# Output norm, routing and experts of the second half in two quarters, with expert chunks in pairs on both partition halves

## The chip, the cores and the metric

The kernel runs on all 8 cores of one Trainium2 chip. Each core takes 4 of the 32 batch rows, 64 time steps each, 256 tokens of width 128; the cores don't communicate. The metric is the device time of the slowest core, in microseconds (us). TensorE multiplies, VectorE, ScalarE and GpSimd do elementwise work, SyncE (SP) issues DMAs. SBUF and PSUM have 128 partitions.

## What is computed

Four residual blocks on x (32, 64, 128), all float32; g are gates, `ctx` a second input of the same shape:

```python
x = x + tanh(g_xattn[0]) * cross_attention(layernorm(x), ctx)   # 16 heads of 64, 64 own keys + 128 memory keys, output weights
x = x + tanh(g_ffn[0]) * ffn(layernorm(x))                      # 3 layers of +-1 weights: 128 -> 512 -> 512 -> 128, relu
x = x + tanh(g_xattn[1]) * recurrence(layernorm(x), ctx)
x = x + tanh(g_ffn[1]) * experts(layernorm(x))

def recurrence(q, c):                  # 64 steps in time
    r = decay * r + c_t * c_t          # per feature
    inp = (q_t * r) @ Wi.T + bi
    gate = sigmoid(inp @ Wg.T + bg)
    state = tanh((gate * state + (1 - gate) * inp) @ A.T + inp @ Bm.T)
    out_t = state @ Wo.T + bo

def experts(h):                        # 32 experts of inner size 64 and a shared one
    s = sigmoid(h @ gate_w.T)          # best 4 of 8 groups of 4, in them the best 8 experts, weights normalised
    return sum_e w[:, e] * ((silu(h @ wg[e].T) * (h @ wu[e].T)) @ wd[e].T) + shared(h)
```

## The kernel before, in words

A core's 256 tokens are two halves by time: half 0 is steps 0 to 31 of its four batch rows (128 tokens), half 1 steps 32 to 63. A half fills the 128 partitions. Every block is written as stages, and each engine's order of stages is written out by hand: `PE_AT`, `ACT_AT`, `DVE_AT`, `POOL_AT` give each stage's instances a slot, `in_order` sorts them, and `run` issues them. An engine works its list strictly in order; semaphores join the engines.

The recurrence is a ring through three engines, once per time step for 4 tokens a core: ScalarE `tanh` writes `state` (L469), VectorE `step` writes `gated` (L656), TensorE `step` multiplies by `half_a` into the PSUM tile `B_Z` (L922). `IN_TILES` lists steps whose matmul is done as two of 64 stationary columns. Between two ring instructions of an engine its list has other stages: the rest of the attention (`tr_p`, `out`, `proj`), the first FFN of half 1 (`L1`, `L2`, `L3`), transposes with no other use than keeping TensorE busy (`warm`, L769), and, from step 33 on, the experts of half 0.

The output part of a half h: `ro` multiplies the half's states by Wo (L931), `res2` on VectorE adds the residual (L597) and takes mean and variance (L506 to L532), `pow2` on GpSimd and `norm2` on VectorE give the reciprocal deviation, `T2` transposes (L865), `xf` writes `x_f` (L661), `logit` multiplies by the routing weights (L936), `sig` takes the exponential on ScalarE (L476), and `rt1` to `rt5` on VectorE choose groups and experts and write `chosen` (L670 to L702). The 2048 expert columns are 8 chunks of 256 (4 experts), the shared expert is a ninth chunk. For a chunk k: `G` and `U` on TensorE (L948, L958; shared L952) fill a bank of `B_GU` (ring of 4 banks), `silu` on ScalarE (L484), `up` on VectorE in two instructions (L712, L715), `weigh` on GpSimd multiplies by `chosen` (L397), `Th` transposes (L969), `evac_h` copies to `h_t` on ScalarE (L492), `dn` adds the down product into `B_DN` (L988; shared L977). `res3` adds the residual (L722), and SP stores the half (L316).

```python
def rows_of_chunk(c):
    return CW if c < NCH else I          # CW = 256, NCH = 8, I = 64
...
nc.tensor.matmul(B_GU[k % RING][:, 0:CW], x_f[:, h, :], expert[:, 0, CW * c:CW * c + CW], start=True, stop=True)
```

A float32 matmul call shows as two MATMUL records, a transpose as one. The attention's `outputs` uses 64 stationary columns at partitions 0 and 64 of PSUM (L842, L847).

In this order the norm of half 1 and everything of its experts stand behind the last step (`ro1` in slot 236 of TensorE, after step 62 in 235). Of half 0, `dn6` to `dn8`, `Th8` and `up8` stand there or just before.

## Time and profile before

| | us |
|---|---|
| three runs | 137.97, 140.88, 138.82; median 138.82 |
| the profiled execution | 138.79 |
| its span on the slowest core (core 0) | 137.3 |
| spans of the eight cores | 137.3, 133.6, 135.3, 135.1, 135.6, 134.7, 135.9, 136.6 |
| busy on core 0: TensorE, VectorE, ScalarE, GpSimd | 124.6, 74.7, 56.3, 42.5 |

The profile is of one execution. Its page gives busy times by engine, the span in 40 slices of 3.43 us, and groups of instructions. PE is TensorE's matmuls, PEld its weight loads, DVE VectorE, ACT ScalarE, POOL GpSimd. PEclk is the granted clock of TensorE, 1.00 for 2.4 GHz and 0.50 for 1.2 GHz. Matmuls are pipelined, so the start of one to the start of the next tells their price better than their durations.

### The profile page before, as it was taken

To read this page: it belongs to the slowest core of one execution; us is meant where nothing else is said; L and a number is where in the kernel's file an instruction comes from. 1 tells how busy PE (TensorE), PEld (TensorE's weight loads), DVE (VectorE), ACT (ScalarE), POOL (GpSimd) and SP (SyncE) were. 2 spreads that over 40 slices of the span, in tenths; PEclk is the share of its full clock that TensorE was granted. 3 is DMA by queue.
4 is the path that set the end of the run, shared out by engine and by line. 5 is a ranking of instruction groups with operands and counts; after the bars stand their busy time and mean duration, and the time that the engine had idled before them with its cause. 6 is when DMAs were issued, how large, how long until landed. Compare 5 with 4: busy or idle time off the path is not lost.

```text
span 137.3 us, 3750 instructions; the slowest of 8 cores (133.6 to 137.3 us)
## 1 busy us (share of the span) xinstructions
PE 124.6 (91%) x1380; PEld 100.5 (73%) x1380; DVE 74.7 (54%) x283; ACT 56.3 (41%) x208; POOL 42.5 (31%) x76
## 2 busy tenths in 40 slices
PE   4989999999879989999899999898989685999993
PEld 4946568788668978887798878665758574888892
DVE  2446677786946578552313254477527423596641
ACT  0425439966565533632231324252546330124560
POOL 2200816787934546330100010101505200215340
PEclk9999999999999999999999999999999955559999
DMA  3999925424676028200000000000000000000000
GB/s 73 235 280 345 304 79 146 84 87 97 122 78 150 23 76 149 88 0 5 0 0 0 5 2 0 0 0 0 2 5 0 0 0 0 5 2 19 0 0 19
DMA packets 4417, 8.51 MB, mean 62 GB/s; under 512 B 624, under 2 KB 1584, under 8 KB 4400
## 3 DMA queue, kind: packets, MB, share of 16 engines
q1 hardware_dynamic: 4400, 8.28, 24.3%
q8 instruction: 11, 0.18, 0.5%
q14 instruction: 6, 0.05, 0.1%
HBM read 8.14 MB, written 0.13 MB: 60 GB/s over the span
## 4 chain that ended last, share of the span: by engine, by line
PE 74%; DMA 8%; DVE 5%; ACT 4%; issue 3%; SPq 3%; DVEq 0%; ACTq 0%
DMA wkq<-in_wkq 8%; PE score_banks L922 7%; PE bank L988 6%; PE bank L922 6%; PE bank L829 5%; PE bank L842 4%; PE score_banks L817 4%; PE bank L769 3%; PE score_banks L948 3%; PE bank L948 3%; PE bank L958 3%; PE score_banks L886 3%; PE bank L858 3%; PE bank L776 3%; PE bank L886 3%
## 5 line engine op out<-in xcount | busy, mean ns | idle before, releaser
L656 DVE SCALAR_TENSOR_TENSOR gated<-gate_th,state 128x4 f32<-128x4 f32 x63 | 11.1, 176 | 29.7 <-ACT state L469 29.2
L336 POOL TENSOR_TENSOR prob<-prob,inv_sum 128x256 f32<-128x256 f32 x32 | 19.3, 625 | 23.6 <-DVE inv_sum L566 23.6
L434 ACT ACTIVATE prob<-score_banks,row_min 128x256 f32<-128x256 f32 x32 | 15.0, 474 | 9.0 <-DVE row_min L562 5.2
L397 POOL TENSOR_TENSOR hid<-gu,chosen 128x256 f32<-128x256 f32 x16 | 9.8, 614 | 26.6 <-DVE gu L715 17.7
L922 PEld LDWEIGHTS score_banks<-gated,half_a 128*128 128x128 f32 (+1 forms) x78 | 9.6, 183 | 9.2 <-DVE gated L656 8.1
L769 PE MATMUL bank<-ident 128*128 128x128 f32 x78 | 14.6, 326 | 1.8 <-POOL ident L322 1.8
L328 POOL TENSOR_TENSOR rstd<-mean_var,minus_half 128x1 f32<-128x1 f32 (+1 forms) x7 | 4.0, 577 | 38.9 <-DVE mean_var L511 38.9
L922 PE MATMUL score_banks<-gated,half_a 128*128 128x4 f32 (+1 forms) x78 | 11.6, 246 | 2.8 <-DVE gated L656 2.6
L469 ACT ACTIVATE state<-score_banks 128x4 f32<-128x4 f32 x32 | 5.7, 178 | 18.6 <-PE score_banks L922 18.5
L469 ACT ACTIVATE state<-bank 128x4 f32<-128x4 f32 x32 | 5.7, 178 | 17.4 <-PE bank L922 17.2
L769 PEld LDWEIGHTS bank<-ident 128*128 128x128 f32 x78 | 10.9, 167 | 1.9 <-issue 1.7
L571 DVE COPY pt<-bank 128x512 f32<-128x512 f32 x16 | 11.0, 687 | 2.1 <-PE bank L829 1.8
L562 DVE TENSOR_REDUCE row_min<-score_banks 128x2 f32<-128x512 f32 x16 | 10.9, 682 | 1.9 <-PE score_banks L821 1.8
L922 PEld LDWEIGHTS bank<-gated,half_a 128*128 128x128 f32 (+1 forms) x82 | 8.2, 162 | 5.0 <-DVE gated L656 3.2
L922 PE MATMUL bank<-gated,half_a 128*128 128x4 f32 (+1 forms) x82 | 10.8, 236 | 0.9 <-DVE gated L656 0.9
L988 PE MATMUL bank<-expert,h_t 128*128 128x128 f32 x64 | 11.3, 311 | 0.0
L829 PE MATMUL bank<-ident,prob 128*128 128x128 f32 x64 | 9.9, 278 | 0.0
L988 PEld LDWEIGHTS bank<-expert,h_t 128*128 128x128 f32 x64 | 9.7, 219 | 0.1
L829 PEld LDWEIGHTS bank<-ident,prob 128*128 128x128 f32 x64 | 7.4, 143 | 0.7
L817 PE MATMUL score_banks<-keys,q_t 64*32 64x128 f32 x256 | 7.2, 281 | 0.4 <-ACT prob L434 0.4
L842 PE MATMUL bank<-pt,mv 128*64 128x128 f32 x64 | 7.0, 296 | 0.3 <-issue 0.2
L858 PE MATMUL bank<-wo,o_t 128*128 128x128 f32 x32 | 5.9, 293 | 1.4 <-issue 1.4
(172 smaller groups left out, 244.1 us busy)
## 6 DMA issues: line engine op xcount, KB each, us to landing
expert<-in_gate_w SPq DMA_DIRECT2D x4, 256.0 KB, 3.4
expert<-in_up_w SPq DMA_DIRECT2D x4, 256.0 KB, 3.8
expert<-in_down_w SPq DMA_DIRECT2D x4, 256.0 KB, 3.9
wv<-in_wv SPq DMA_DIRECT2D x1, 512.0 KB, 6.7
bv_bc<-in_bv SPq DMA_DIRECT2D x1, 512.0 KB, 8.4
mv<-in_mv SPq DMA_DIRECT2D x1, 512.0 KB, 10.5
wkq<-in_wkq SPq DMA_DIRECT2D x1, 512.0 KB, 11.3
wo<-in_wo SPq DMA_DIRECT2D x1, 512.0 KB, 12.3
```

The lines of the kernel that those rows point to most:

```text
L336: nc.gpsimd.tensor_tensor(pb, pb, inv_sum[:, i % 2, q:q + 1].to_broadcast([P, 2 * P]), ALU.mult).wait_op(s_inv, i + 1, GE).then_inc(s_pn, 1)
L434: nc.scalar.activation(prob[:, i % 2, q, :], B_S[i % 2][:, q, 0:2 * P], ACT.Exp, bias=row_min[:, i % 2, q:q + 1], scale=-1.0, accum_out=ro ...
L469: nc.scalar.activation(of_step(state[:, h, :], t), of_step(B_Z[h][:, 0:TH], t), ACT.Tanh).wait_op(s_z, t + 1, GE).then_inc(s_st, 1)
L562: nc.vector.tensor_reduce(row_min[:, i % 2, :], B_S[i % 2][:, :, 0:2 * P], AX.X, ALU.min).wait_op(s_s, i + 1, GE).then_inc(s_mx, 1)
L571: nc.vector.tensor_copy(pt[:, i % 2].rearrange("p q n c -> p (q n c)"), B_T[:]).wait_op(s_t, i + 1, GE).then_inc(s_pt, 1)
L656: nc.vector.scalar_tensor_tensor(out=gated[:, t % 2, :], in0=of_step(gate_th[:, n // SH, :], n), scalar=1.0, in1=of_step(state[:, t // SH, ...
L769: nc.tensor.transpose(idle[:, 0:P], ident[:], ident[:])
L817: nc.tensor.matmul(B_S[i % 2][rows, e, 0:P], q_t[hs, j, h, b], keys[hs, 0, j, :], start=True, stop=True)
L829: mm = nc.tensor.transpose(B_T[:, P * (2 * q + n):P * (2 * q + n) + P], prob[:, i % 2, q, P * n:P * n + P], ident[:]).wait_op(s_pn, NP * i ...
L842: nc.tensor.matmul(B_O[es, 0:TH], mv[:, hs], pt[:, i % 2, e, 0, :], start=True, stop=False)
L922: mm = nc.tensor.matmul(of_step(B_Z[t // SH][cs, 0:TH], t), half_a[:, 0, cs], gated[:, (t - 1) % 2, :], start=False, stop=True, skip_group ...
L988: mm = nc.tensor.matmul(B_DN[:, 0:D], h_t[:, k % RING, P * i:P * i + P], expert[:, 2, P * m:P * m + P], start=m == 0, stop=False).wait_op( ...
```

## The change

The second half is cut into quarters: m = 0 is half 0 as before, m = 1 is steps 32 to 47, m = 2 steps 48 to 63, 64 tokens each. `state`, `inp`, `gate_th`, `drive` and `B_Z` of half 1 are laid out by quarter (quarter, batch row, step), through the order in which tokens of x are given and the access patterns of `evac_o` and `ret`.

- `ro`, `res2`, `pow2`, `norm2`, `T2`, `xf`, `logit`, `sig`, `rt1` to `rt5`, experts, `res3` and the store are done for each m. In a quarter, the 64 tokens stand twice, on partitions 0 to 63 and again on 64 to 127.
- Expert chunks 2c and 2c+1 form a pair: the first on the lower, the second on the upper partitions. Each `G` and `U` of a pair is two matmul calls of 64 stationary columns; each `dn` is four calls of 64; `chosen` is rearranged to `paired` by two instructions in `rt5`. A quarter has 4 pairs and a shared chunk: 19 chunks in all instead of 18.
- `x_q` holds the residual of each quarter on both partition halves. Four DMAs copy it there from `x_tok` once the bias is added (`s_xb1`). `res3` of a quarter is two instructions, the lower and the upper half of `B_DN`.
- `B_GU` is a ring of 3 banks (`RG`); `B_X` gets a bank of its own. The rings in SBUF stay at 4.
- All orders are written anew. `ro1` (quarter 1) stands after step 47, its `G`, `U` up to pair 12 in the slots of steps 51 to 60, `rt51` at VectorE's step 59. `ro2` stands behind step 62. In the front, `exp30`, `exp31` and `out12` come after the first step or tanh; the second FFN layer of half 1 has one piece a step.

```diff
@@ orders, TensorE and VectorE, their ends
-    L2=(..., 128, 130, 131, 133, 135, 137, 139, 140), ... ro=(167, 236), T2=(172, 237), logit=(177, 239),
+    L2=(..., 126, 128, 130, 132, 134, 136, 138, 140), ... ro=(164, 206, 246), T2=(169, 212, 253), logit=(172, 216, 255),
-    res2=(108, 156), norm2=(113, 158), xf=(111, 157), rt1=(116, 159), ... rt5=(128, 163), res3=(167, 174)
+    res2=(108, 140, 168), norm2=(112, 145, 171), xf=(111, 144, 170), rt1=(115, 148, 173), ... rt5=(126, 162, 178), res3=(169, 181, 184)
-IN_TILES = (8, 9, 13, 20, 23, 24, 25, 26, 29, 30, 31, 39, 49, 55, 57, 60, 62)
+IN_TILES = (8, 12, 21, 24, 25, 26, 27, 28, 29, 30, 31, 47)
@@ buffers
-        B_GU = (wide[1][:, 0, :], wide[1][:, 1, :], bank[2], bank[3])
+        B_GU = (wide[1][:, 0, :], bank[2], bank[3])
-        RING = len(B_GU)
-        B_X = wide[0][:, 0, :]
+        RING = 4
+        B_X = wide[1][:, 1, :]
+        NPAIR = NCH // 2
+        FIRST = (0, NC1, NC1 + NPAIR + 1)
+        LAST = (NC1, NC1 + NPAIR + 1, NC1 + 2 * NPAIR + 2)
@@ SP
-                for h in range(NH):
-                    sp.wait_ge(s_r3[h], 1)
-                    sp.dma_start(out[TH * h:TH * h + TH, :], x_tok[:, h, :]).then_inc(s_out, 16)
+                sp.wait_ge(s_xb1, 3)
+                for r in range(2):
+                    for d in range(2):
+                        sp.dma_start(x_q[QT * d:QT * d + QT, r, :], x_tok[QT * r:QT * r + QT, 1, :]).then_inc(s_xq, 16)
+                sp.wait_ge(s_r3[0], 1)
+                sp.dma_start(out[0:TH, :], x_tok[:, 0, :]).then_inc(s_out, 16)
+                for r in range(2):
+                    sp.wait_ge(s_r3[1 + r], 2)
+                    sp.dma_start(out[TH + QT * r:TH + QT * r + QT, :], x_q[0:QT, r, :]).then_inc(s_out, 16)
@@ VectorE, residual2 of a quarter
+                    if m == 1:
+                        dve.wait_ge(s_xq, 16 * 4)
+                    c, xq, bn = column(m), x_q[:, m - 1, :], s_bn[column(m)]
+                    nc.vector.scalar_tensor_tensor(out=xq, in0=B_X[:, 0:D], scalar=gates[:, 1:2], in1=xq, op0=ALU.mult,
+                                                   op1=ALU.add).wait_op(s_ro[m], 1, GE).then_inc(s_r2[m], 1)
@@ VectorE, residual3 of a quarter
+                    for d in range(2):
+                        nc.vector.scalar_tensor_tensor(out=xq, in0=B_DN[QT * d:QT * d + QT, 0:D], scalar=gates[0:QT, 3:4], in1=xq, op0=ALU.mult,
+                                                       op1=ALU.add).wait_op(*((s_dn, LAST[m]), (s_r3[m], 1))[d], GE).then_inc(s_r3[m], 1)
@@ TensorE
+                    for d in range(2):
+                        mm = nc.tensor.matmul(B_X[QT * d:QT * d + QT, 0:D], state[:, 1, QT * (m - 1):QT * m], l1_w[:, WO1, :], start=True,
+                                              stop=True).wait_op(s_st, SH + QS * m, GE)
+                def two_rows(dst, m, weights, c):
+                    for d in range(2):
+                        rows, at = slice(QT * d, QT * d + QT), CW * (2 * c + d)
+                        mm = nc.tensor.matmul(dst[rows], x_f[:, m, rows], weights[:, at:at + CW], start=True, stop=True)
+                    return mm
@@ TensorE, down
-                        m = TPC * c + i
-                        mm = nc.tensor.matmul(B_DN[:, 0:D], h_t[:, k % RING, P * i:P * i + P], expert[:, 2, P * m:P * m + P],
-                                              start=m == 0, stop=False).wait_op(s_hc, k + 1, GE)
+                        for d in range(1 if m == 0 else 2):
+                            rows, n = (slice(0, P), TPC * c + i) if m == 0 else (slice(QT * d, QT * d + QT), TPC * (2 * c + d) + i)
+                            mm = nc.tensor.matmul(B_DN[rows, 0:D], h_t[:, k % RING, P * i + rows.start:P * i + rows.stop],
+                                                  expert[:, 2, P * n:P * n + P], start=c == 0 and i == 0,
+                                                  stop=d == 1 and c == NPAIR - 1 and i == TPC - 1).wait_op(s_hc, k + 1, GE)
```

TensorE's list behind step 62 reads now: G13, ro2, Th9, dn6, dn7, Th10, dn8, Th11, T22, dn9, logit2, G14, U12, G15, U13, G16, Th12, Th13, U14, dn10, dn11, dn12, G17, U15, dn13, Th14, G18, Th15, Th16, dn14, dn15, Th17, Th18, dn16, dn17, dn18 (instances count through all three m; the U of pair k is numbered without the shared chunks). VectorE's: up12, res22, res30, xf2, norm22, up13, rt12, rt22, rt32, rt42, up14, rt52, up15, up16, res31, up17, up18, res32. In the loop TensorE has, in the slots after steps 47 to 61: ro1 U7 dn0; dn1; T21 Th4 G8; logit1 dn2; G9 U8; Th5 G10; U9; dn3; dn4; Th6 G11; dn5; Th7 U10; G12; U11; Th8. VectorE has res21 after its step 48, then up7; xf1 norm21; rt11 at 52; rt21 54; up8; up9; rt31 57; up10; rt41 rt51 59; up11 61.

## Rows read from the trace of the kernel before

**Rows 1.** The list of cores: span and mean granted clock of TensorE.

```profile
core 0: 137.3 us, clock 0.948
core 1: 133.6 us, clock 0.987
```

**Rows 2.** The page's 40 slices: TensorE's busy share in tenths.

```profile
PE   4989999999879989999899999898989685999993
```

**Rows 3.** Windows of core 0: us, busy (x instructions) by engine, PEclk, DMA, GB/s.

```profile
109.40:123.10 13.70, 11.51 (x46) 9.59 (x46) 6.69 (x35) 3.11 (x12) 0.88 (x3) 0.50 0.01 1
106.00:109.00 3.00, 2.01 (x19) 1.47 (x18) 1.50 (x6) 1.19 (x6) 1.23 (x3) 1.00 0.00 0
114.70:137.30 22.60, 18.80 (x101) 16.31 (x101) 12.33 (x46) 7.10 (x20) 6.02 (x11) 0.80 0.02 7
```

**Rows 4.** Timeline of core 0, steps and first weigh: start, us, engine, line, names [idle <-releaser].

```profile
85.58 0.18 ACT L469 ACTIVATE state<-score_banks 128x4 f32<-128x4 f32 x1 [1.25 <-PE score_banks L922]
...
86.81 0.18 ACT L469 ACTIVATE state<-score_banks 128x4 f32<-128x4 f32 x1 [1.05 <-PE score_banks L922]
...
90.30 0.18 ACT L469 ACTIVATE state<-score_banks 128x4 f32<-128x4 f32 x1 [0.31 <-PE score_banks L922]
...
91.49 0.18 ACT L469 ACTIVATE state<-score_banks 128x4 f32<-128x4 f32 x1 [1.01 <-PE score_banks L922]
...
95.60 1.19 POOL L397 TENSOR_TENSOR hid<-gu,chosen 128x256 f32<-128x256 f32 x2 [8.84 <-DVE chosen L702]
...
114.50 0.18 ACT L469 ACTIVATE state<-score_banks 128x4 f32<-128x4 f32 x1 [1.21 <-PE score_banks L922]
```

**Rows 5.** Windows of core 1: the stretch behind its last tanh.

```profile
112.80:133.60 20.80, 16.97 (x101) 15.04 (x101) 12.12 (x46) 7.10 (x20) 6.00 (x11) 0.92 0.03 7
```

**Rows 6.** Timeline of core 0, TensorE from its step 3 to its step 5.

```profile
59.45 0.39 PE L922 MATMUL bank<-gated,half_a 128*128 128x4 f32 x2
...
60.30 0.39 PE L922 MATMUL bank<-gated,half_a 128*128 128x4 f32 x2
60.62 0.44 PE L842 MATMUL bank<-pt,mv 128*64 128x128 f32 x4
60.89 0.40 PE L847 MATMUL bank<-pt,v_own 128*64 128x64 f32 x8
61.22 0.39 PE L922 MATMUL bank<-gated,half_a 128*128 128x4 f32 x2
```

**Rows 7.** Timeline of core 0, chunks in the tail.

```profile
129.10 0.61 POOL L397 TENSOR_TENSOR hid<-gu,chosen 128x256 f32<-128x256 f32 x1 [0.48 <-DVE gu L715]
...
129.16 0.61 PE L988 MATMUL bank<-expert,h_t 128*128 128x128 f32 x4
...
129.61 0.60 PE L958 MATMUL score_banks<-expert,x_f 128*128 128x256 f32 x2
...
129.93 0.42 DVE L712 SCALAR_TENSOR_TENSOR silu<-silu,bank 128x256 f32<-128x256 f32 x1 [0.91 <-ACT silu L484]
130.04 0.38 PE L969 MATMUL score_banks<-ident,hid 128*128 128x128 f32 x2
...
130.26 0.61 PE L988 MATMUL bank<-expert,h_t 128*128 128x128 f32 x4
```

**Rows 8.** The page's DMA issues: names, count, KB, us to landing.

```profile
out_x<-head SPq DMA_DIRECT2D x2, 64.0 KB, 1.5
```

**Rows 9.** Timeline of core 1, residual to transpose behind its last state.

```profile
113.35 0.35 DVE L597 SCALAR_TENSOR_TENSOR head<-score_banks,gates,head 128x128 f32<-128x128 f32 x1 [1.16 <-PE score_banks L931]
...
114.75 0.47 PE L865 MATMUL score_banks<-ident,x_n 128*128 128x128 f32 x1 [1.44 <-DVE x_n L532]
```

**Rows 10.** Timeline of core 0, routing's first and last instruction, the last residual.

```profile
118.92 0.18 DVE L670 TENSOR_SCALAR sgm<-sgm 128x32 f32<-128x32 f32 x1 [0.64 <-ACT sgm L476]
...
121.87 0.30 DVE L702 TENSOR_SCALAR chosen<-chosen,wsum,rstd_sq 128x32 f32<-128x32 f32 x1
...
135.00 0.35 DVE L722 SCALAR_TENSOR_TENSOR head<-bank,gates,head 128x128 f32<-128x128 f32 x1 [2.11 <-PE bank L977]
```

More of the change, by code:

```diff
@@ L59 @@
 PIECES = 4
+QS = 16
+QT = B * QS
+NM = 3
+RG = 3
 INPUTS = {
@@ L934, in logits @@
-                def logits(h):
-                    pe.wait_ge(s_wr2, 1)
-                    nc.tensor.matmul(B_X[:, 0:E], x_f[:, h, :], route_2[:], start=True, stop=True).wait_op(s_xf[h], 1, GE).then_inc(s_lg[h], 1)
+                        nc.tensor.matmul(B_X[:, 0:D], state[:, 0, :], l1_w[:, WO1, :], start=True,
+                                         stop=True).wait_op(s_st, SH, GE).then_inc(s_ro[0], 1)
+                        return
+                    pe.wait_ge(s_sg[m - 1], 1)
+                    for d in range(2):
+                        mm = nc.tensor.matmul(B_X[QT * d:QT * d + QT, 0:D], state[:, 1, QT * (m - 1):QT * m], l1_w[:, WO1, :], start=True,
+                                              stop=True).wait_op(s_st, SH + QS * m, GE)
@@ new lines, in recurrence_out, with third_x, logits @@
+                    mm.then_inc(s_ro[m], 1)
+                def third_x(m):
+                    nc.tensor.transpose(B_X[:, 0:TH], x_n[:, 0 if m == 0 else 2 - m, :], ident[:]).wait_op(
+                        s_xn[column(m)], 5 if m == 0 else 1, GE).then_inc(s_t2[m], 1)
+                def logits(m):
+                    pe.wait_ge(s_wr2, 1)
+                    nc.tensor.matmul(B_X[:, 0:E], x_f[:, m, :], route_2[:], start=True, stop=True).wait_op(s_xf[m], 1, GE).then_inc(s_lg[m], 1)
+                def two_rows(dst, m, weights, c):
+                    for d in range(2):
+                        rows, at = slice(QT * d, QT * d + QT), CW * (2 * c + d)
+                        mm = nc.tensor.matmul(dst[rows], x_f[:, m, rows], weights[:, at:at + CW], start=True, stop=True)
+                    return mm
@@ new lines, in gate_products @@
+                    if is_shared(k):
+                        if m == 0:
+                            pe.wait_ge(s_ws, 16)
+                        nc.tensor.matmul(dst[:, 0:2 * I], x_f[:, m, :], shared_gu[:], start=True, stop=True).then_inc(s_g, 1)
+                    elif m == 0:
+                        nc.tensor.matmul(dst[:, 0:CW], x_f[:, m, :], expert[:, 0, CW * c:CW * c + CW], start=True, stop=True)
+                    else:
+                        two_rows(dst[:, 0:CW], m, expert[:, 0, :], c)
@@ L954, in up_products @@
                 def up_products(k):
[L955 removed]
+                    m, c = chunk_of(k)
+                    dst = B_GU[k % RG][:, CW:2 * CW]
                     if k == 0:
                         pe.wait_ge(s_we[1], 16 * PIECES)
[L958 to L959 removed]
+                    if m == 0:
+                        mm = nc.tensor.matmul(dst, x_f[:, m, :], expert[:, 1, CW * c:CW * c + CW], start=True, stop=True)
+                    else:
+                        mm = two_rows(dst, m, expert[:, 1, :], c)
@@ L1053 @@
     }
-    xs = arr(x).reshape(NCORES, B, NH, SH, D).transpose(0, 1, 3, 2, 4).reshape(NCORES, P, NH * D)
+    halves = arr(x).reshape(NCORES, B, NH, SH, D)
+    second = halves[:, :, 1].reshape(NCORES, B, 2, QS, D).transpose(0, 2, 1, 3, 4).reshape(NCORES, P, D)
+    xs = np.concatenate([halves[:, :, 0].reshape(NCORES, P, D), second], axis=2)
     cs = arr(ctx_1024).reshape(NCORES, T, D)
@@ L1061 @@
     res = run_bass_kernel_spmd(nc, in_maps, core_ids=list(range(NCORES)))
-    ys = np.stack([res.results[c]["out_x"] for c in range(NCORES)]).reshape(NCORES, NH, B, SH, D)
-    return lay(ys.transpose(0, 2, 1, 3, 4)).reshape(B_ALL, S, D)
+    ys = np.stack([res.results[c]["out_x"] for c in range(NCORES)]).reshape(NCORES, NH, P, D)
+    first = ys[:, 0].reshape(NCORES, B, SH, D)
+    second = ys[:, 1].reshape(NCORES, 2, B, QS, D).transpose(0, 2, 1, 3, 4).reshape(NCORES, B, SH, D)
+    return lay(np.stack([first, second], axis=2)).reshape(B_ALL, S, D)
```

284 lines of the change are left out of this document (156 added, 128 removed).

## The prediction

> **What bounds the kernel now.** I read the list of cores first [rows 1]. The slowest core sets the metric, and the eight differ although they run the same program: core 0 takes 137.3 us at a mean granted clock of 0.948, core 1 takes 133.6 at 0.987. The profiled execution took 138.79 us for a span of 137.25, so 1.5 us lie outside the span, and it stands 0.03 from the median of 138.82. My sum is therefore made on core 0 and ends with +1.5.
>
> The page's slices come next: TensorE is busy to nine tenths or more in most of them, and dips only late [rows 2]. So I looked at windows for its clock. On core 0 it is at 1.2 GHz (0.50) from 109.4 to 123.1, and just before that TensorE was busy for only 2.01 of the 3 us from 106 to 109 [rows 3]. With two levels, the mean clocks give the time at the lower one: 2 x 0.052 x 137.3 = 14.3 us on core 0, 2 x 0.013 x 133.6 = 3.5 on core 1 [rows 1]. The spans differ by 3.7 us for 10.8 us more at half clock, 0.34 us lost for each.
>
> The timeline then splits the span in three. Up to the tanh of step 32 at 85.58 there are projections, attention and the first 32 steps. From there to the last tanh, at 114.50, run the other 31 steps of the recurrence, 28.9 us [rows 4]. After it come 22.6 us of tail on core 0 [rows 3] and 20.8 on core 1 [rows 5]: output norm, routing and nine expert chunks of the second half, none of which can begin before the last state, then the store.
>
> A step is a ring ScalarE tanh, VectorE product, TensorE matmul. With one filler of up to some 0.43 us between two of its matmuls it takes 0.85 us (59.45 to 60.30) [rows 6]; with two big ones, "U1 G2", beside the routing's first five VectorE instructions it takes 1.19, and with residual and statistics (res2) on VectorE 1.23 [rows 4]. So a step hides half a microsecond of other work, and what is over that is paid whole. In the tail nothing is hidden: a chunk costs VectorE two instructions of 0.42 us, GpSimd 0.61, and TensorE, from start to start, 0.43 for each of its two projections (129.61 to 130.04), 0.22 for transposes (130.04 to 130.26) and 0.45 for the down products (129.16 to 129.61) [rows 7].
>
> **The change part by part.**
>
> *Chunks on both partition halves.* A quarter is 64 tokens. Its eight chunks are done as four pairs, chunk 2c on partitions 0 to 63 and 2c+1 on 64 to 127, plus the shared one. VectorE, ScalarE and GpSimd thus see 5 chunk instructions instead of 9, each as long as before, since 256 elements a partition stay 256. TensorE has two calls of 64 stationary columns where one of 128 stood. Whether this costs double hangs on the two column halves working at once. The trace has such calls: the attention's L842, four passes of 128 moving columns on 128*64 tiles, is followed 0.27 us later by L847 [rows 6], while four passes of 128 columns on the full array (L988) take 0.45 [rows 7]. So I take pairs as parallel: 0.43 for a pair's G or U, 0.45 for its down products. The bound above is serial, 0.86 and 0.9; below nothing can be gained.
>
> *Changing tile shape.* The quarter's calls are 128*64, the step's matmul stays 128*128. A step with a 64-column filler takes 0.92 (60.30 to 61.22) against 0.85 [rows 6], so both switches cost 0.07. The Trainium skill, TensorEngine Tiling (Array Packing), Key Properties, says that changing the tiling mode drains TensorE; if each switch waited out a pass of some 0.28 us, eight such steps would add about 4 us and give 138. The trace shows a seventh of that.
>
> *Before step 32.* The order changes but the work is the same. Two steps that held two second-layer pieces each now hold one. At 1.19 against 0.85 [rows 4, 6] that is -0.7. The front (attention in another order, two exponentials and an output moved past the first tanh) I cost at nothing, with ±1.5: TensorE is busy nearly throughout [rows 2], so a reordering only shifts its work.
>
> *Steps 33 to 63.* Output norm, routing and the whole first-layer products of quarter 1 (steps 32 to 47) move in here, behind state 47. 31 steps at 0.86 are 26.7. Longer ones, each priced by the excess of a comparable step: res2 of half 0 and of quarter 1, 0.38 each; x_f with the Newton step in one slot, twice, 0.3 each; best_groups twice, 0.34 each; groups_left with best_experts in one slot, 0.5 (1.2 us of VectorE work); rt4 with rt5 in one slot, now two products, 0.45; "ro1 U7 dn0" and "G9 U8" on TensorE, 0.45 each; some nine steps with a transpose and a projection or a 64-column filler, together 0.8. Sum 4.7, so 31.4 us against 28.9 before: +2.4.
>
> *The copy of the residual.* x_q is filled by four 32 KB DMAs on SP after bias1, which GpSimd does behind weigh0. weigh0 starts at 95.60 before [rows 4]; routing is two steps earlier now, so about 93.5, bias1 ends near 94.7, four issues and a landing of 1.5 us [rows 8] give 98. The first reader, res2 of quarter 1, is due near 99.5 in front of a step on VectorE. If the copy were late the ring would stand still, and everything behind it on VectorE; cover 1 to 2 us, cost 0.
>
> *The tail.* Call the end of the last tanh T. Left over: quarter 1's weighing, transposes and down products (its weights are ready only at step 59's slot), and quarter 2. ro2 ends at T+0.35, after an up12 that fits ahead of it. Residual to transpose is 1.4 (113.35 to 114.75) [rows 9]; the transpose would be at T+1.75, but stands behind Th9, dn6, dn7, Th10, dn8, Th11 on TensorE (0.22+0.45+0.45+0.22+0.2+0.22), so at 2.2; x_f ends at 3.05, logits 3.4, exponential 3.75. VectorE has the Newton step and up13 until 4.1. Routing is 3.25 (118.92 to 122.17) [rows 10], up14 is put inside it (0.84): weights at T+8.2. Then up15, up16, up17 (2.5), res3 of quarter 1 in two parts (0.75) and up18 (0.45): T+12.0. Weigh, transpose, copy, down product of the shared chunk: 0.3+0.3+0.3+0.5, T+13.7 with a little of the wait for weigh17. Two residual parts 0.75, then from the end of the last VectorE instruction to the end of the span 1.9 (135.35 to 137.25) [rows 10]: T+16.4. TensorE's own sum is 11.2 us, under VectorE's, so at full clock it isn't the bound. Against 22.6: -6.2. In these 16.4 us VectorE is what is late next, not TensorE.
>
> **Sum:** 137.25 - 0.7 + 2.4 - 6.2 = 132.75, +1.5 = **134.3 us**. Core 1 gives the same by another way: its tail begins 1.9 us earlier (112.8 against 114.7) [rows 3, 5], so its loop took about 27.0, and 133.6 - 0.7 + (31.4 - 27.0) - (20.8 - 16.4) = 132.9. This takes the clock as never low: from step 48 on each step of TensorE has a filler now, where four of the old ones had none, and TensorE has 2 us of work while the last residual runs, where it waited 1.4 before.
>
> **The rivals.**
>
> *The clock falls again.* For it: TensorE's work in the tail is 11.2 of 16.4 us and comes in pieces between T+9 and T+13; before, it fell after a stretch busy to two thirds [rows 3]. Against: core 1 had 3.5 us of it in all [rows 1]. With 8 us of the tail at 1.2 GHz, as on core 0, TensorE does 4 us of its 11.2 in them, becomes the bound and ends 2 to 3 us later: 136.8.
>
> *The loop stretches.* Quarter 1 puts 8 projections, its norm and its routing between steps, and all wait on each other through four in-order queues: one late x_q, x_f or up chunk holds the ring. If each of ten slots loses 0.3 more than I priced: 137.3, no change within what can be told.
>
> *Column halves one after the other* (slower). In fp32 each call is two passes. If the passes of the second half wait for both of the first, the eight projections of quarter 1 add 0.43 each less nothing that a full step could hide, +3.2 in the loop; the tail's TensorE work grows by 8 x 0.43 + 8 x 0.45 = 7.0 to 18.2 us, passes VectorE's and ends 5.3 later: 142.8. It decides from some 7 of these 8.5 us, so nearly all overlap has to be lost. Against it: L842's 0.27 for four passes. The Trainium skill, TensorE: Matmul & The Clock Gate, What overlaps and what doesn't, has matmuls strictly in order, by which only the second and third of four passes could overlap: 0.64 instead of 0.43, about 137. The trace speaks for two rounds, not three.
>
> **How the numbers follow.** Chances: forecast 0.62; clock 0.18; loop 0.12; serial halves 0.08. The likeliest gives 134.3, its own range 132.3 to 136 from the ±1.5 of the front and ±1 of loop and tail. The clock and loop cases reach 138.5. Range 131.5 to 139, which leaves out the serial case and the extremes. Two per cent is about what a measurement here can tell from no change: faster is below 136.04, slower above 141.6. The forecast case and a little of the clock case are faster, less its upper edge: 0.62; serial halves, slower, 0.08; the rest 0.30.
>
> **What would show it.** The last tanh near 116.3 and the end 16.4 us after it; G, U and down calls on 128*64 tiles that start two by two and fill 0.43 us; five up pairs instead of nine behind the last state; PEclk at 9 to the end; no wait of VectorE on a DMA at res2 of quarter 1. I am wrong if the steps after the 48th average over 1.15 us, if routing begins later than T+5, or if the clock is at half in the tail.

## The result and the profile after

The kernel after takes 136.76 us (median of 20 runs, 136.01 to 161.13) beside 139.56 for the kernel before on the same chips (20 runs, 137.84 to 156.84). The ratio is 0.9877 with a 95% interval of [0.9852, 0.9902]: 1.2% faster, where 3.3% was forecast (134.3 of 138.82). This ratio, like every one below, is of the undisturbed runs alone, those within some 1.5% of the fastest of their kernel (18 of 20 after, only 10 of 20 before, whose time scatters more); the medians over all 20 have a ratio of 0.980.

The profiled execution took 138.75 us for a slowest span of 137.2, so 1.5 us lie outside the span, as before. Four rows of its list of cores, to be held against [rows 1]:

```profile
core 0: 135.6 us, clock 0.987
...
core 4: 135.1 us, clock 0.983
...
core 6: 133.6 us, clock 1.000
core 7: 137.2 us, clock 0.983
```

Core 7 waited for attention weights (`wkq`) 19 us into the program, has its first tanh 2 us later than the others, and is left aside. Core 6 never lost the clock. Cores 0 and 4 did, and took 1.5 to 2 us more. In the 18 runs compared, the cores at a mean clock of 1.0 have a mean span of 133.4 us (58 cores), and those at 0.987 have 134.7 (49). Every one of these runs has two to six cores below 0.99, and in 14 of the 18 one of them is the slowest; in the other four the slowest kept the clock and has a span of 135.0 to 135.6.

Windows of core 6, whose columns are those of [rows 3]: from the end of the tanh of step 32 to the end of the last tanh, and from there to the end.

```profile
85.40:116.20 30.80, 29.50 (x190) 20.34 (x188) 22.08 (x107) 13.22 (x56) 8.41 (x15) 1.00 0.02 6
116.20:133.60 17.40, 13.99 (x139) 9.83 (x137) 11.03 (x46) 5.89 (x18) 4.15 (x8) 1.00 0.03 8
```

The loop is longer than before (30.8 against 28.9 on core 0 and 27.15 on core 1) and the tail is shorter (17.4 against 22.6 and 20.8) [rows 3, 5]. In the tail VectorE is busy for 11.0 us instead of 12.1 to 12.3. The five chunk instructions in place of nine are mostly a matter of where the work stands: quarter 1's were moved, not saved.

Windows of core 0: before its last step, behind it, and its whole tail.

```profile
114.00:116.00 2.00, 1.47 (x11) 0.80 (x9) 1.35 (x4) 0.86 (x4) 1.12 (x2) 1.00 0.02 4
116.20:119.50 3.30, 3.30 (x18) 2.77 (x19) 2.02 (x7) 1.02 (x5) 1.57 (x3) 0.55 0.00 0
116.60:135.60 19.00, 15.57 (x139) 11.03 (x137) 11.06 (x46) 5.93 (x18) 4.17 (x9) 0.91 0.03 8
```

TensorE was busy for 1.47 of 2.00 us, then worked at a granted clock of 0.55, that is nearly all at 1.2 GHz, just where nothing hides it. This core's tail is 19.0 us, with the same instructions as the 17.4 of core 6.

Timeline of core 6 behind the last state (start, us, engine, line), with T = 116.20 as the end of the last tanh:

```profile
116.02 0.18 ACT L506 ACTIVATE state<-score_banks 128x4 f32<-128x4 f32 x1
...
118.79 0.27 PE L1007 MATMUL score_banks<-ident,x_n 128*128 128x128 f32 x1
...
120.05 1.08 PE L1018 MATMUL bank<-expert,x_f 128*64 128x256 f32 x8
...
120.48 0.24 DVE L724 TENSOR_SCALAR sgm<-sgm 128x32 f32<-128x32 f32 x1 [0.17 <-ACT sgm L514]
...
120.96 1.03 PE L1018 MATMUL score_banks<-expert,x_f 128*64 128x256 f32 x8
...
124.16 0.61 DVE L763 TENSOR_SCALAR paired<-chosen,wsum,rstd_sq 64x16 f32<-64x16 f32 x2
...
128.18 0.22 DVE L776 TENSOR_TENSOR gu<-silu,score_banks 128x64 f32<-128x64 f32 x1
...
129.24 1.09 PE L1079 MATMUL bank<-expert,h_t 128*64 128x128 f32 x16
...
130.26 0.43 PE L1067 MATMUL bank<-shared_down,h_t 64*64 64x128 f32 x2
130.73 0.73 DVE L789 SCALAR_TENSOR_TENSOR x_q<-bank,gates,x_q 64x128 f32<-64x128 f32 x2 [2.33 <-PE bank L1067]
```

Four things can be read from it: routing's first VectorE instruction at T+4.3, the weights at T+8.6, the last up chunk at T+12.2, and the last residual at T+15.3, followed by 2.1 us of store. A pair's G and U together (8 passes in two column halves) fill the 0.91 us from 120.05 to 120.96, 0.45 for each product, about as one full-width product before (0.43) [rows 7].

### The profile page after: what moved, and what is told of

The parts are those of the page before. It is cut to its first block, busy times and chain, and to the rows that moved or that the text cites. A ratio compares the mean times of both kernels' runs of the same rounds, so it can differ in the third digit from the quotient of the medians.

```text
span 137.2 us, 3935 instructions; the slowest of 8 cores (133.6 to 137.2 us)
## 1 busy us (share of the span) xinstructions
PE 125.3 (91%) x1443; PEld 96.5 (70%) x1443; DVE 82.2 (60%) x317; ACT 57.1 (42%) x211; POOL 43.4 (32%) x78
## 4 chain that ended last, share of the span: by engine, by line
PE 64%; DVE 11%; DMA 10%; issue 6%; SPq 3%; ACT 2%; POOL 1%; DVEq 0%; POOLq 0%
DMA wkq<-in_wkq 10%; PE score_banks L990 6%; PE bank L990 5%; PE bank L897 5%; PE bank L1079 5%; PE score_banks L885 4%; PE bank L910 4%; PE score_banks L954 3%; PE bank L836 3%; PE bank L926 3%; PE bank L843 3%; PE bank L954 3%; PE bank L915 2%; PE score_banks L1058 2%; PE bank L1018 2%
## 5 line engine op out<-in xcount | busy, mean ns | idle before, releaser
L710 DVE SCALAR_TENSOR_TENSOR gated<-gate_th,state 128x4 f32<-128x4 f32 x63 | 11.6, 184 | 22.6 <-ACT state L506 22.2
L361 POOL TENSOR_TENSOR rstd<-mean_var,minus_half 128x1 f32<-128x1 f32 (+1 forms) x8 | 4.6, 572 | 33.8 <-DVE mean_var L548 32.6
L836 PE MATMUL bank<-ident 128*128 128x128 f32 x73 | 13.3, 325 | 1.8 <-POOL ident L355 1.8
L506 ACT ACTIVATE state<-bank 128x4 f32<-128x4 f32 x32 | 5.7, 177 | 18.2 <-PE bank L990 17.4
L506 ACT ACTIVATE state<-score_banks 128x4 f32<-128x4 f32 x32 | 5.7, 177 | 17.4 <-PE score_banks L990 17.0
L836 PEld LDWEIGHTS bank<-ident 128*128 128x128 f32 x73 | 10.1, 167 | 1.9 <-issue 1.8
L1079 PE MATMUL bank<-expert,h_t 128*64 128x128 f32 (+1 forms) x96 | 10.3, 293 | 0.0
L1079 PEld LDWEIGHTS bank<-expert,h_t 128*64 128x64 f32 (+1 forms) x96 | 8.5, 166 | 0.7 <-issue 0.3
L431 POOL TENSOR_TENSOR hid<-gu,paired 128x256 f32<-128x256 f32 x8 | 4.9, 613 | 11.1 <-DVE paired L763 8.3
L431 POOL TENSOR_TENSOR hid<-gu,chosen 128x256 f32<-128x256 f32 x8 | 4.9, 612 | 11.0 <-DVE chosen L759 7.6
## 6 DMA issues: line engine op xcount, KB each, us to landing
wo<-in_wo SPq DMA_DIRECT2D x1, 512.0 KB, 14.5
```

Of the source, the lines that this page charges most:

```text
L506: nc.scalar.activation(of_step(state[:, h, :], t), of_step(B_Z[h][:, 0:TH], t), ACT.Tanh).wait_op(s_z, t + 1, GE).then_inc(s_st, 1)
L710: nc.vector.scalar_tensor_tensor(out=gated[:, t % 2, :], in0=of_step(gate_th[:, n // SH, :], n), scalar=1.0, in1=of_step(state[:, t // SH, ...
L836: nc.tensor.transpose(idle[:, 0:P], ident[:], ident[:])
L1079: mm = nc.tensor.matmul(B_DN[rows, 0:D], h_t[:, k % RING, P * i + rows.start:P * i + rows.stop], expert[:, 2, P * n:P * n + P], start=c == ...
```

## The experiments

Every time below that is split in three is read so: first tanh to the tanh of step 32, from there to the last tanh ("loop"), both from start to start, and from the end of the last tanh to the end of the span ("tail"). A window that begins at the start of the one tanh and ends at the end of the other is 0.18 longer than the loop. The kernel before has 29.6 / 27.15 to 29.5 / 20.8 to 22.7 on its eight cores, the kernel after 29.8 / 30.8 / 17.4, or 18.8 to 19.0 where the clock fell.

**1. The kernel before, kept busy.** Thirty transposes of the identity into PSUM banks that are idle, 16 between late steps and 14 around the last output product. Nothing of the computation changes. Two of the six groups also wait for work beside them (`WARM_WAIT`), which the lines below leave out.

```diff
 PE_AT = dict( ...
-    ... 164, 166, 170, 173))
+    ... 164, 166, 170, 173, 209.5, 222.5, 226.5, 232.5, 235.3, 236.5))
-WARM_AT = (... (3, 3))
+WARM_AT = (... (3, 3), (1, 4), (7, 4), (7, 4), (7, 4), (7, 4), (7, 10))
```

> The kernel before, unchanged but for 30 more keep-busy transposes: four each in the empty slots after steps 49, 55, 57 and 60, four ahead of ro1 and ten behind it, where TensorE waited 1.4 us for the residual. Theory A (the gain of the change is the clock that no longer falls; by itself the new order costs in the loop what it gives back in the tail): the mean clocks rise from about 0.96 to 0.985 or more, the slowest core comes near 134.5 to 135.5 us and the time near 136.5, a ratio of 0.98 to 0.99 to the kernel before, as much as the change itself gave. Theory B (the gain is the shorter tail): the fillers add 0.03 us to each of four steps and nothing is gained, ratio 0.995 to 1.005.

Measured: ratio to the kernel before 0.9678 [0.9623, 0.9734], a gain beyond what even theory A allowed. In three of its six runs one core still had a mean clock of 0.987; the median over all six is 135.7, beside 139.52, a ratio of 0.973. The spans of its cores are 130.6 to 132.5. Windows of its core 6, the slowest: loop, tail, and the stretch that is busy for 2.01 of 3.00 us in [rows 3].

```profile
85.33:112.66 27.33, 26.28 (x177) 19.57 (x178) 14.76 (x74) 11.53 (x50) 5.83 (x10) 1.00 0.00 1
112.66:132.50 19.84, 17.07 (x115) 15.09 (x113) 11.97 (x46) 7.06 (x21) 6.02 (x11) 1.00 0.03 8
106.00:109.00 3.00, 2.89 (x27) 2.23 (x26) 1.53 (x6) 1.01 (x5) 0.97 (x2) 1.00 0.00 0
```

Loop and tail are now 27.15 and 19.85 on all eight cores. The scatter of the kernel before behind step 32 was thus the clock's. And thirty instructions that compute nothing gain more (3.2%, by the medians over all runs 2.7%) than the change does (1.2% and 2.0%).

**2. The kernel after, kept busy.** Seven transposes before the last steps and ahead of the third output product; the first group waits for the routing's exponential (`WARM_WAIT`, left out below).

```diff
-    ... 163, 167, 170))
+    ... 163, 167, 170, 241.5, 243.5, 245.5))
-WARM_AT = (... (3, 3))
+WARM_AT = (... (3, 3), (7, 2), (7, 4), (7, 1))
```

> The changed kernel with seven more keep-busy transposes: two after step 60, four after step 61, one ahead of ro2. In its profile TensorE was busy for 0.66 to 0.76 of the two microseconds there, and on some cores the clock fell 1 to 2 us later. Theory A: no core falls to 1.2 GHz any more, the slowest core goes from about 135.0 to 133.8 and the ratio to the kernel before from 0.988 to 0.979. Theory B (low stretches of the clock come from elsewhere, or cost little): clocks of 0.984 to 0.987 remain on several cores, ratio 0.986 to 0.99.

Measured: 0.9766 [0.9721, 0.9812]; no core below 0.99 in any of its six runs; 29.8 / 30.8 / 17.5. The interval lies apart from that of the kernel after, so the fall behind the last step costs it about 1.1%. At one clock the two kernels can now be compared: 29.6 + 27.15 + 19.85 = 76.6 for the order before and 29.8 + 30.8 + 17.45 = 78.05 for the quarters. The change itself **costs** 1.45 us: +0.2, +3.65, -2.4. All eight cores of each profile agree on this to within 0.1. The times of all runs can't show it, as the one low core in half of the first experiment's runs hides it: medians 135.70 and 135.76.

The +3.65 has two parts, which the tanh of step 48 divides. It stands at 99.89 on core 6 of the first experiment and at 100.48 on core 6 of the kernel after, whose tanh of step 32 starts at 85.23:

```profile
99.89 0.18 ACT L484 ACTIVATE state<-score_banks 128x4 f32<-128x4 f32 x1 [0.67 <-PE score_banks L940]
```

```profile
85.23 0.18 ACT L506 ACTIVATE state<-score_banks 128x4 f32<-128x4 f32 x1 [1.26 <-PE score_banks L990]
...
100.48 0.18 ACT L506 ACTIVATE state<-score_banks 128x4 f32<-128x4 f32 x1 [0.72 <-PE score_banks L990]
```

Up to it the new order takes 15.25 us against 14.56 (85.33 to 99.89), 0.7 more, though nothing of quarter 1's norm or routing runs there yet: this is the new order of half 0's work. From it to the last tanh the new order takes 15.54 against 12.59, 2.95 more.

**3. Quarters' projections twice.** The same products are issued a second time into the same place, which is the load that serial column halves would have put on the projections (the down products are left as they are).

```diff
                     for d in range(2):
                         rows, at = slice(QT * d, QT * d + QT), CW * (2 * c + d)
+                        nc.tensor.matmul(dst[rows], x_f[:, m, rows], weights[:, at:at + CW], start=True, stop=True)
+                    for d in range(2):
+                        rows, at = slice(QT * d, QT * d + QT), CW * (2 * c + d)
                         mm = nc.tensor.matmul(dst[rows], x_f[:, m, rows], weights[:, at:at + CW], start=True, stop=True)
```

> The changed kernel with each G and U of the quarters issued twice (the same products into the same bank, the second starting anew), so their TensorE work is what it would be if the two column halves came one after the other. If the halves run at once, as the profile's 0.455 us from pair to pair says, this adds 0.44 us to each of 16 products: some 0.3 us to each of seven steps and, in the tail, up to 3.5 us less what VectorE hides: span 136 to 139, ratio 1.01 to 1.03. If VectorE bounds the tail as I predicted, only the loop's part shows, ratio 1.00 to 1.01.

Measured: 1.0185 [1.0134, 1.0237]. Windows of core 1, loop and tail:

```profile
84.84:119.10 34.26, 33.05 (x222) 22.81 (x222) 22.61 (x109) 13.36 (x56) 8.41 (x15) 1.00 0.02 5
119.10:139.70 20.60, 17.38 (x170) 12.10 (x169) 11.05 (x45) 5.82 (x17) 4.16 (x8) 1.00 0.03 7
```

The loop grows by 3.3 us and the tail by 3.1 (the first window holds 0.18 more than the loop). The rival's size for the loop (3.2) was right and its premise wrong: in the kernel after the halves do run at once. The tail's 3.1, of the 3.5 that were added there, also shows that TensorE's products lie on its path nearly whole, where I had expected VectorE to hide them.

**4. Steps in the quarters' tile shape.** All steps from 32 on go to the array as two column halves.

```diff
-IN_TILES = (8, 12, 21, 24, 25, 26, 27, 28, 29, 30, 31, 47)
+IN_TILES = (8, 12, 21, 24, 25, 26, 27, 28, 29, 30, 31, 32, 33, ... every step ..., 61, 62)
```

> The changed kernel with the step's matmul in two calls of 64 stationary columns in all steps from the 32nd on (IN_TILES). If changing the tile shape costs about 0.1 to 0.15 us each time TensorE is what a step waits for, the steps beside 64-column projections get 0.1 to 0.2 us shorter (1.17 becomes 1.0, 0.90 becomes 0.80), and those beside full-width fillers stay at 0.85 or reach 0.78: steps 33 to 63 go from 30.8 to 29.5 us and the ratio from 0.988 to 0.980. If the shape change costs nothing, or full-width fillers now pay what the others save: 30.8 and 0.988.

Measured: 0.9788 [0.9745, 0.983]; loop 30.41 instead of 30.8, tail 17.5 where the clock held and 18.8 where it fell (two to six cores in each run). TensorE of core 6 of the kernel after, a transpose and a 64-column product between two steps, and then the product alone:

```profile
105.65 0.39 PE L990 MATMUL score_banks<-gated,half_a 128*128 128x4 f32 x2
...
106.82 0.39 PE L990 MATMUL score_banks<-gated,half_a 128*128 128x4 f32 x2
107.14 0.65 PE L1018 MATMUL bank<-expert,x_f 128*64 128x256 f32 x4
107.72 0.39 PE L990 MATMUL score_banks<-gated,half_a 128*128 128x4 f32 x2
```

and the same of core 4 of this kernel:

```profile
105.61 0.23 PE L990 MATMUL score_banks<-gated,half_a 128*64 128x4 f32 x4
...
106.68 0.28 PE L990 MATMUL score_banks<-gated,half_a 128*64 128x4 f32 x4
...
107.44 0.23 PE L990 MATMUL score_banks<-gated,half_a 128*64 128x4 f32 x2
```

The step with both fillers takes 1.07 instead of 1.17, the one with the product 0.76 instead of 0.90. The loop's 0.4 us is a balance: behind the tanh of step 48, among 64-column products, it gets 0.64 shorter (15.55 to 14.91, medians of the cores), and ahead of it, among full-width ones, 0.23 longer (15.27 to 15.50). That is less than the 1.3 expected, and more than nothing.

**5 and 6. Half of the fillers each.** The kernel before with the 16 transposes between steps alone, and with the 14 around the output product alone.

```diff
 # between steps alone
-    ... 209.5, 222.5, 226.5, 232.5, 235.3, 236.5)
+    ... 209.5, 222.5, 226.5, 232.5)
 # around the output product alone
-    ... 209.5, 222.5, 226.5, 232.5, 235.3, 236.5)
+    ... 235.3, 236.5)
```

> The kernel before with only the sixteen keep-busy transposes in the empty slots after steps 49, 55, 57 and 60. If the clock falls because of the thin stretch of 106 to 109 us, this alone keeps it up through the last steps: steps 33 to 63 take 27.1 to 27.3 us on every core (before: 27.15 to 29.5), while the wait of 1.4 us for the residual behind the last step may still bring it down for a few us in the tail: ratio 0.975 to 0.985. If the wait in the tail is what matters, the loop stays uneven and the ratio above 0.99.

> The kernel before with only the fourteen keep-busy transposes around ro1. If the thin stretch in the loop is the cause, the clock falls as before at 109 to 114 us, comes back sooner perhaps, and the ratio is 0.985 to 1.0. If the wait behind the last step is the cause, the ratio is that of the filled kernel, 0.97.

Measured: between steps alone 0.9834 [0.9777, 0.9891], around the output product alone 0.996 [0.9898, 1.0022], both together 0.9678. Windows of core 4 of the first, from within its last loop part on:

```profile
106.00:109.00 3.00, 2.88 (x27) 2.27 (x26) 1.38 (x6) 1.01 (x5) 0.81 (x2) 1.00 0.00 0
...
113.00:116.00 3.00, 1.56 (x9) 1.52 (x9) 1.91 (x9) 0.00 (x0) 0.81 (x2) 0.60 0.00 0
```

Its loop is 27.16 on every core, but on five of the eight the clock falls behind the last state (112.5 on core 4), in the pause of norm and transpose, and its tails take 19.8 to 22.4. Windows of core 0 of the second:

```profile
106.00:109.00 3.00, 1.93 (x19) 1.40 (x17) 1.52 (x6) 1.00 (x5) 0.95 (x2) 1.00 0.00 0
109.00:112.00 3.00, 2.52 (x18) 2.00 (x17) 0.85 (x5) 1.33 (x6) 0.00 (x0) 0.67 0.00 0
112.00:115.00 3.00, 3.00 (x17) 2.76 (x18) 0.17 (x1) 0.35 (x3) 0.00 (x0) 0.50 0.00 0
```

Here it falls within the loop already, as in the kernel before, on seven of the eight cores; the eighth kept it and has 27.16 and 19.86. So there are two gaps. A fill of the second alone is worth little while the first stands: its ratio can't be told from 1, though the interval reaches down to 0.99 and the tails of this profile are 1.2 us shorter on the mean of the cores (20.74 against 21.94).

**7. Quarter 1's products behind the last step.** The second experiment's kernel with G, U, silu and up of quarter 1 moved out of the loop; its norm and routing stay in it. Some of half 0's transposes and down products move to earlier slots with it.

```diff
-    warm=(... 167, 170, 241.5, 243.5, 245.5)
+    warm=(... 167, 170, 234, 237, 239)
 # G and U of the quarter's four pairs and shared chunk: from between steps 47 to 61
 # to behind step 63, ahead of ro2; silu and up after them on ScalarE and VectorE
```

> The changed kernel with fillers, and the G, U, silu and up of quarter 1's four pairs moved behind the last step; its output norm and routing stay between the steps. It gives the rate at which the loop and the tail exchange. If a product hidden in a step costs the ring 0.05 to 0.3 us and 0.44 in the tail, the loop gets 1.5 to 2.5 us shorter (30.8 to 28.3 to 29.3) and the tail 3.5 us longer (17.5 to 21): span 1 to 2 us longer than the filled one, about 135 us. If the loop pays the full price for them, the loop gets 3.5 shorter and the span stays at 133.3.

Measured: 1.031 [1.0204, 1.0417], 142.77 us over two runs. Windows of core 0:

```profile
104.00:108.00 4.00, 2.39 (x16) 1.87 (x16) 2.27 (x14) 1.67 (x8) 0.00 (x0) 1.00 0.00 0
108.00:112.00 4.00, 4.00 (x19) 3.66 (x20) 1.15 (x8) 0.90 (x4) 0.29 (x1) 0.50 0.00 0
```

The emptied steps let the clock fall in the loop on every core, here from 108 on. Both terms moved at once and this run settles nothing; experiment 11 repeats it.

**8. The front's order alone.** The first experiment's kernel with the order of the kernel after up to step 31 on every engine, and the old order from there.

```diff
-    step=(95, 98, 100, ... ), ...        # positions up to step 31 from the kernel before
+    step=(94, 97, 99, ... ), ...         # positions up to step 31 from the kernel after
-IN_TILES = (8, 9, 13, 20, 23, 24, 25, 26, 29, 30, 31, 39, 49, 55, 57, 60, 62)
+IN_TILES = (8, 12, 21, 24, 25, 26, 27, 28, 29, 30, 31, 39, 49, 55, 57, 60, 62)
```

> The kernel before with fillers, and with the changed kernel's order of stages on all four engines up to step 31 only. I priced the front at -0.7 us with the rest nil. In the two profiles step 0 starts at about the same time and steps 1 to 32 take 29.8 instead of 29.6, so the new front should be worth nothing: first tanh within 0.3 us of the filled kernel's 54.6 on average over cores, the ratio 0.965 to 0.975 in undisturbed runs. A ratio of 0.96 would mean that the reordered front does help and the quarters cost more than they seem.

Measured: 0.9673 [0.9618, 0.9728], 133.9 us, 133.8 to 134.2 over four runs, and no core low in any of them. It is the best version of the study. Windows of core 3 (span 131.8, clock 1.000), cut at 111.80, 0.15 ahead of the end of its last tanh, and three rows of its timeline:

```profile
84.60:111.80 27.20, 26.14 (x175) 19.45 (x176) 14.78 (x74) 11.37 (x50) 5.82 (x10) 1.00 0.00 1
111.80:131.60 19.80, 17.20 (x115) 15.24 (x114) 11.97 (x46) 7.19 (x21) 6.00 (x11) 1.00 0.03 8
```

```profile
111.77 0.18 ACT L521 ACTIVATE state<-score_banks 128x4 f32<-128x4 f32 x1 [0.60 <-PE score_banks L977]
...
118.50 0.30 DVE L754 TENSOR_SCALAR chosen<-chosen,wsum,rstd_sq 128x32 f32<-128x32 f32 x1
...
127.22 0.22 DVE L767 TENSOR_TENSOR gu<-silu,score_banks 128x64 f32<-128x64 f32 x1
```

The first 32 steps take 29.76 against 29.6 in the first experiment, and the first tanh starts at 54.9 on the mean of the cores against 54.6: the new front as a whole is worth nothing. Beside core 6 of the kernel after, the half has its weights at T+6.85 where the quarter has them at T+8.6. From weights to last up chunk the half needs 8.64 us with nine up chunks behind its weights, the quarter 3.63 with four.

**9 and 10. Tile-shaped steps in both filled kernels.**

```diff
-IN_TILES = (8, 12, 21, 24, 25, 26, 27, 28, 29, 30, 31, 39, 49, 55, 57, 60, 62)   # of 8
-IN_TILES = (8, 12, 21, 24, 25, 26, 27, 28, 29, 30, 31, 47)                       # of 2
+IN_TILES = (8, 12, 21, 24, 25, 26, 27, 28, 29, 30, 31, 32, 33, ... every step ..., 61, 62)
```

> The filled kernel before with the new front and the step's matmul in two calls of 64 columns in all steps from the 32nd on. In the changed kernel that took the loop from 30.8 to 30.4 us. If a step beside one full-width filler of 0.43 us can reach 0.78 instead of 0.85, the loop goes from 27.16 to about 26.0; if full-width fillers then pay a change of tile shape twice, it stays at 27.2 or gets longer. Span 130.7 to 131.8, ratio 0.96 to 0.967, and the fastest version so far if it is not slower.

> The changed kernel with both the seven fillers and the two-call steps. The two gains are independent: loop 30.4, tail 17.5, no core at 1.2 GHz, spans 132.3 to 134, ratio 0.972 to 0.975. It stays 1.0 us or more behind the old order with fillers, because at one clock the quarters cost 3.65 us in the loop for 2.4 in the tail.

Measured: 9 has 0.9722 [0.9653, 0.9791] and a loop of 27.87, longer than the 27.16 of 8, where I had expected it shorter (the intervals of the two ratios overlap; the loops are these on all eight cores of each). 10 has 0.9772 [0.9719, 0.9825] with a loop of 30.43; against 2 that can't be told from no change. TensorE's steps of 9, and of 8, over a transpose with a full-width product, and then over a product alone, the same stages in both:

```profile
97.42 0.28 PE L977 MATMUL score_banks<-gated,half_a 128*64 128x4 f32 x4
...
98.44 0.28 PE L977 MATMUL score_banks<-gated,half_a 128*64 128x4 f32 x4
...
99.28 0.28 PE L977 MATMUL score_banks<-gated,half_a 128*64 128x4 f32 x4
```

```profile
97.04 0.38 PE L977 MATMUL score_banks<-gated,half_a 128*128 128x4 f32 x2
...
97.97 0.32 PE L977 MATMUL score_banks<-gated,half_a 128*128 128x4 f32 x2
...
98.75 0.39 PE L977 MATMUL score_banks<-gated,half_a 128*128 128x4 f32 x2
```

From start to start on TensorE, the step with transpose and product takes 1.02 against 0.93 and the next, with the product alone, 0.84 against 0.78: 1.86 against 1.71 for the two, 0.15 us more. So halves are not the better shape for a step in itself: under fillers of their own shape they gain, under full-width ones they lose.

**11. Experiment 7 with its gaps filled.** 25 transposes stand where the products had stood.

```diff
-    warm=(... 170, 234, 237, 239),
+    warm=(... 170, 234, 237, 239, 218.5, 219.5, 221.5, 226.5, 230.5, 232.5, 233.5),
-WARM_AT = (... (7, 2), (7, 4), (7, 1))
+WARM_AT = (... (7, 2), (7, 4), (7, 1), (6, 6), (6, 3), (6, 4), (6, 3), (6, 3), (6, 4), (6, 2))
```

> The kernel with quarter 1's G and U behind the last step again, now with 25 keep-busy transposes where they stood, since without them the clock fell within the loop and hid the exchange rate. With the clock kept, the loop shows what a quarter's products cost there beyond fillers of nearly the same length on the full array: 29.5 to 30 us if changing the tile shape and the double slot after step 51 cost 0.8 to 1.3 in all, 30.8 if the price is not theirs but that of the norm, the routing and the up chunks on VectorE. Tail 21 to 21.5, span near 136.5 if the clock holds there.

Measured: 1.0006 [0.9957, 1.0055]; in six of its eight runs no core is below 0.99. Windows of core 0, loop and tail:

```profile
84.60:114.30 29.70, 28.27 (x187) 21.43 (x185) 19.26 (x100) 11.58 (x51) 6.63 (x12) 1.00 0.02 6
114.30:135.50 21.20, 17.73 (x171) 12.37 (x171) 13.92 (x52) 7.64 (x22) 5.97 (x11) 1.00 0.03 8
```

Against 2 (30.8 and 17.5) the loop is 1.05 shorter and the tail 3.7 longer. Quarter 1's products are thus well placed in the loop. What makes it long is the rest: 29.75 - 27.15 = 2.6 us. Of these, 0.7 lie ahead of the tanh of step 48, as in the kernel after (15.26 against 14.56), and belong to the new order of half 0's work. The other 1.9 lie behind it (14.50 against 12.60), where quarter 1's output product, norm, transpose and routing run; that they are the cause is argued from this place, as no run took them out. On core 6 of the kernel after the tanhs stand 1.45 apart over "ro1 U7 dn0", with res2 of quarter 1 on VectorE, against 0.86 for a plain step. They stand 1.21 apart at step 62, where VectorE's own product shows 0.53 us instead of 0.17 and TensorE waits 0.24 for it.

## Why the prediction was wrong

The pairs run on both halves at once as forecast, and the time fell within the range; but the gain is 1.2% and not 3.3%. Core 0 of the kernel after against the sum, in us:

| term | forecast | measured on core 0 | where the difference lies |
|---|---|---|---|
| tanh of step 32 | 84.9 (-0.7) | 85.65 | -0.7 came, and was lost again in steps priced at nothing |
| loop | 31.4 | 30.8 | -0.6 |
| tail | 16.4 | 18.9 | +1.0 of order, +1.5 of clock |
| outside the span | 1.5 | 1.5 | |

84.9 + 31.4 + 0.2 + 16.4 = 132.9 against 85.65 + 30.8 + 0.2 + 18.9 = 135.6.

**"This takes the clock as never low" failed.** I argued it from the fillers behind step 48 and did not look at the last two steps and the norm behind them, though I had read that the old fall came after a stretch busy to two thirds [rows 3]. The clock falls there again on two to six cores of each run, and costs each about 1.5 us; experiment 2 takes that away. The third of my signs of being wrong, the clock at half in the tail, came true. I had this as the rival with 0.18 and 136.8 us, which is what was measured, but with a stretch of 8 us at half clock in the tail that costs 2 to 3 us. It is 3.4 us at its head and costs 1.5; that the totals meet is luck, made up by the order's 1.0 and the front.

**The tail's own length was 1.0 short.** Up to the last up chunk the sum nearly holds: T+12.2 measured, T+12.0 forecast, although the transpose came at 2.6 and not 2.2 and the weights at 8.6 and not 8.2. Then I sent the shared chunk's down product right behind its copy. On TensorE it stands behind the down products of the last two pairs (16 passes, from 129.24), so it ends at T+14.5 instead of T+13.7; the store takes 2.1 instead of 1.9. That VectorE and not TensorE would be what is late there did not hold either: experiment 3 finds 3.1 of 3.5 us of added TensorE work in the tail's length.

**The front's -0.7 came, and the cost put at nothing took it back.** The two steps of the kernel before that held two second-layer pieces took 1.12 and 1.22, here the first of them, up to the tanh of step 17, on core 1 of the kernel before and core 6 of the kernel after:

```profile
70.60 0.18 ACT L469 ACTIVATE state<-bank 128x4 f32<-128x4 f32 x1 [0.68 <-PE bank L922]
71.72 0.18 ACT L469 ACTIVATE state<-bank 128x4 f32<-128x4 f32 x1 [0.94 <-PE bank L922]
```

```profile
70.72 0.18 ACT L506 ACTIVATE state<-bank 128x4 f32<-128x4 f32 x1 [0.68 <-PE bank L990]
71.57 0.18 ACT L506 ACTIVATE state<-bank 128x4 f32<-128x4 f32 x1 [0.68 <-PE bank L990]
```

Both now take 0.85, which is -0.64. But the first three steps, where the moved exponentials and output now stand, take 3.36 instead of 2.99, the two before the tanh of step 11 take 2.31 instead of 2.18, and the three before that of step 31 take 2.85 instead of 2.46, together +0.9. I had put the reordering at nothing, with the argument that it "only shifts" TensorE's work. Experiment 8 has this front with the old rest: steps 0 to 32 take 29.76, 0.15 more than the old order.

**The loop's +2.4 was near as a sum on core 0, and wrong as the price of the move.** 31.4 was forecast and 30.8 measured. But core 0's old 28.9 held the low clock from 109.4 on [rows 3]; at full clock the old loop is 27.15, so the move costs 3.65. In the same way the old tail is 19.85 and not 22.6. By my own figures at one clock, -0.7 + (31.4 - 27.15) - (19.85 - 16.4), the change would have gained nothing (+0.1). All of my forecast gain was the clock's return, which I had put down to the pairs and the shorter tail. I had both numbers for core 1 and used them as a check of the sum, where they would have split it.

**What held.** No wait of VectorE on the copy of the residual: its four DMAs stand at 95.12 on SP, and the first reader starts at 100.78. SyncE of core 6:

```profile
95.12 2.42 SPq L344 DMA_DIRECT2D x_q<-head  x4
```

The column halves are parallel: 0.91 us from the G of one pair to that of the next (120.05 to 120.96), 0.45 for each product, and a product that stands alone is followed by the step 0.58 us later (107.14 to 107.72, experiment 4). The Trainium skill, TensorE: Matmul & The Clock Gate, What overlaps and what doesn't, says that matmuls start and end strictly in the order of the program. My estimate of 0.64 took from it that both passes of one call come ahead of the next call's, which gives three rounds; the trace doesn't agree with that estimate. In what order the four passes are issued no run shows. Changing tile shape cost little: 0.1 to 0.14 for a step where TensorE is waited for, 0.64 us behind the tanh of step 48 (experiment 4), where I had 0.07 a step. The Trainium skill, TensorEngine Tiling (Array Packing), Key Properties, says that changing the tiling mode drains TensorE. The trace agrees in so far as such a change costs time, at some 0.1 us each and not the 4 us of my bound.

**Open.** Why on the same instructions one core keeps the clock and the next does not (cores 0 and 6 of the kernel after). Where in the first experiment's kernel the one low core of three runs still loses it. Which slots of half 0's new order cost the 0.7 us, and how the 1.9 behind them divide between VectorE's queue and TensorE's; no run took the third norm out.

## What to carry to other kernels

When the clock of one execution differs by core, take the shortest loop and the shortest tail over all cores, or better, fill TensorE's gaps with idle transposes, and make the sum between kernels at one clock (the shortest tail before, 20.8, still held some low clock; filled it is 19.85); a change that fills gaps as a side effect will otherwise be credited with the clock. Try the filler first: here 30 of them gave 3.2% in the old order (2.7% by the medians), and at one clock that order was ahead of the restructured one by 1.45 us. Moving work under a ring of steps paid for the products by themselves (3.7 us of tail for 1.05 of loop), but they can't go there without the norm and transpose ahead of them, and the whole move cost 3.65 us of loop for 2.4 of tail (whether it pays with quarter 1's routing left behind the last step no run tried). And a term for "the order changes, the work is the same" needs a price: here three stretches of steps grew by 0.9 us in sum.

## What the hardware showed beyond that

- Transposes of the identity into an idle bank hold the granted clock at 1.00. Thirty of them, or seven, in gaps in which TensorE would be busy for 1.93 of 3.00 us or 1.47 of 2.00, were enough in most runs (in three of six runs of the first one core still fell to 0.987); the loop did not get longer by them (27.15 with and without).
- Cores that lost the clock for 3.4 us mostly set the time of all. The kernel after has 133.4 us on the mean of the cores that kept it and 134.7 on those that did not, and one of the latter is the slowest in 14 of 18 runs.
- A matmul on tiles of another shape than its neighbour costs 0.09 to 0.14 us in either direction: 64-column product beside a full-width step (0.90 against 0.76), full-width product and transpose beside a two-column step (1.02 against 0.93). From tanh to tanh a full-width product alone shows no such cost (0.84 with the step in halves, 0.85 with the whole step).
- Four calls on two column halves, eight passes of 256 columns each, fill 0.91 us; four such full-width passes would fill 0.86, twice the 0.43 of [rows 7].
